# A transformer block on one core: probabilities transposed by DMA, q/k scaling on GpSimd, v bias folded into the projection, x of batch 0 loaded first

**Profiler page.** One profiled execution on the slowest core, in us unless ns is written; L12 is line 12 of the kernel. 1 busy time (PEld: TensorE's weight loads), 2 busy tenths in 40 slices (PEclk: granted clock), 3 DMA queues, 4 the chain that ended last, 5 costly groups with the idle time before them and its releaser, 6 DMA issues.

```text
span 193.4 us, 4375 instructions
## 1 busy us (share of the span) xinstructions
PE 162.0 (84%) x1392; PEld 134.3 (69%) x1392; DVE 147.1 (76%) x530; ACT 127.9 (66%) x339; POOL 102.5 (53%) x202
## 2 busy tenths in 40 slices
PE   0349887757876998799999989989999999999973
PEld 0349644333644865487987878888889989998972
DVE  1370133879999679999999999999999999848241
ACT  3000115559998599498997879999798597845610
POOL 1139766977899968774327636056722433244220
PEclk9999999999999589999999999999999999999999
DMA  6999300000000000000000000000100000000000
GB/s 126 367 431 413 159 0 0 0 3 3 0 2 3 0 0 2 3 0 3 2 0 5 27 3 0 0 5 2 32 0 27 3 27 5 0 29 3 27 27 27
DMA packets 3926, 8.56 MB, mean 44 GB/s; under 512 B 320, under 2 KB 2368, under 8 KB 3392
## 3 DMA queue, kind: packets, MB, share of 16 engines
q1 hardware_dynamic: 3904, 8.29, 11.9%
HBM read 7.24 MB, written 1.05 MB: 43 GB/s over the span
## 4 chain that ended last, share of the span: by engine, by line
DVE 28%; PE 24%; issue 17%; ACT 17%; DMA 5%; POOL 5%; SPq 2%; POOLq 1%; DVEq 0%; ACTq 0%
ACT e L462 7%; DMA wada<-w_ada_dram 5%; PE ps_qk L718 5%; DVE pT_lo L621 5%; DVE ps_u L615 4%; PE ps_f1a L703 4%; PE ps_f L819 3%; PE ps_misc L727 2%; ACT pT_hi L475 2%; POOL u_sq L406 2%; PE ps_u L749 2%; PE ps_misc L689 2%; ACT h1T L423 2%; DVE stack L600 2%; DVE ss L588 2%
## 5 line engine op out<-in xcount | busy, mean ns | idle before, releaser
L462 ACT ACTIVATE e<-ps_u,nmax 128x128 f32<-128x128 f32 x128 | 36.5, 391 | 3.3 <-DVE nmax L615 2.9
L819 PE MATMUL ps_f<-hidT,wfc 128*128 128x128 f32 x256 | 35.7, 279 | 1.0 <-DVE outT L532 1.0
L406 POOL TENSOR_TENSOR u_sq<-u 128x512 f32<-128x512 f32 x16 | 17.5, 1091 | 33.1 <-ACT u L504 33.1
L615 DVE CUSTOM_DVE_ANT_0 ps_u<-ps_u,sm 128x128 f32<-128x128 f32 x128 | 33.0, 322 | 1.8 <-PE ps_u L749 1.8
L819 PEld LDWEIGHTS ps_f<-hidT,wfc 128*128 128x128 f32 x256 | 31.6, 192 | 1.5 <-issue 1.4
L689 PE MATMUL ps_u<-sm,e 128*128 128x128 f32 x128 | 20.7, 286 | 3.8 <-ACT e L462 3.6
L807 PE MATMUL ps_f1a<-h2T,wfc 128*128 128x128 f32 x128 | 21.0, 287 | 1.6 <-ACT h2T L494 0.7
L621 DVE TENSOR_TENSOR pT_lo<-ps_u,pT_hi 128x512 f16<-128x512 f32 x32 | 21.5, 683 | 1.0 <-ACT pT_hi L475 0.8
L475 ACT CAST pT_hi<-ps_u 128x512 f16<-128x512 f32 x32 | 19.6, 617 | 0.8 <-PE ps_u L689 0.5
L807 PE MATMUL ps_f1b<-h2T,wfc 128*128 128x128 f32 x128 | 19.9, 278 | 0.0
L689 PEld LDWEIGHTS ps_u<-sm,e 128*128 128x128 f32 x128 | 14.1, 143 | 8.0 <-ACT e L462 6.8
(11 more groups left out here) (87 smaller groups left out, 368.8 us busy)
## 6 DMA issues: line engine op xcount, KB each, us to landing
wfc<-w_fc_dram SPq DMA_DIRECT2D x2, 1024.0 KB, 14.7
xn<-x_tok_dram SPq DMA_DIRECT2D x4, 256.0 KB, 8.1
wada<-w_ada_dram SPq DMA_DIRECT2D x1, 1024.0 KB, 10.0
xT<-x_T_dram SPq DMA_DIRECT2D x1, 1024.0 KB, 11.8
out_dram<-outT SPq DMA_DIRECT2D x8, 128.0 KB, 2.2
wqkv<-w_qkv_dram SPq DMA_DIRECT2D x1, 768.0 KB, 7.8
wada<-w_ada_dram SPq DMA_DIRECT2D x1, 512.0 KB, 6.4
sm<-small_dram SPq DMA_DIRECT2D x1, 412.0 KB, 3.2
```

Source lines behind the costliest of these rows:

```text
L406: nc.gpsimd.tensor_tensor(u_sq[:, n % 2], u[:, n % 4], u[:, n % 4], ALU.mult).then_inc(sq2_done, 1)
L462: last = nc.scalar.activation(e[:, i % 2, h], ps_u[i % 2][:, h * S:(h + 1) * S], ACT.Exp, scale=-1.0, bias=nmax[:, i % 2, h:h + 1])
L615: last = nc.vector.tensor_tensor_reduce(out=sc, in0=sc, in1=mask, scale=-1.0, scalar=F32_MAX, op0=ALU.add, op1=ALU.min, accum_out=nmax[:, ...
L819: last = nc.tensor.matmul(ps_f2[:, c * S:(c + 1) * S], wfc2[:, m, c * P:(c + 1) * P], hidT[:, b % 2, m], start=(m == 0 and c == 0), stop=( ...
```

**Timings so far.**

| | before |
|---|---|
| time, median of 3 runs | 192.57 us (192.44 to 194.35) |
| profiled execution, its own time | 195.22 us |
| its span in the profile | 193.4 us |
| TensorE (PE) busy | 162.0 us, 84% |
| VectorE (DVE) busy | 147.1 us, 76% |
| ScalarE (ACT) busy | 127.9 us, 66% |
| GpSimd (POOL) busy | 102.5 us, 53% |
| mean granted TensorE clock | 0.982 |

**Task.**

```python
ada = (silu(cond) @ Wada.T + bada).reshape(B, 1, 6, C)
gamma1, gamma2, scale1, scale2, shift1, shift2 = [ada[:, :, i, :] for i in range(6)]
def attn(xin):
    qkv = (xin @ Wqkv.T + concat([q_bias, 0, v_bias])).reshape(B, S, 3, H, D)
    q, k, v = ...
    qn = q / max(norm(q), 1e-12) * exp(min(scale_mul_log, log(100)))
    kn = k / max(norm(k), 1e-12)
    p = softmax(qn @ kn.T + attn_bias)          # each batch and head: 128 x 128
    return (p @ v) @ Wproj.T + bproj
x = x + attn(layernorm(x) * (scale1 + 1) + shift1) * gamma1
h = gelu_tanh((layernorm(x) * (scale2 + 1) + shift2) @ Wfc1.T + bfc1)
x = x + (h @ Wfc2.T + bfc2) * gamma2
```

**Modification.**

- The probabilities stay as they come out of the exponential (e, now three buffers) and are split there into two float16 parts side by side (p16, four buffers). A DMA transpose on SyncE's queue, one for each unit (2 x 4 x 128 x 128 float16), writes pT. The step flip_p leaves TensorE, and the scores' bank is free once the exponential has read it.
- The multiplication of q and k by their norms (unit) goes from VectorE to GpSimd; the normalization of x (norm1) goes from GpSimd to VectorE. The norms (qk_norm) are worked out for groups of one or two batches.
- The v bias is no longer added on VectorE (read_v): it is multiplied by Wproj once and added to the projection's bias. ScalarE reads v out of PSUM.
- ScalarE reads the transposed q and k out of PSUM as 512 int32 in place of 1024 float16.
- The division by the sum of the probabilities (o_div) is done once for each batch in place of twice.
- x of batch 0 is loaded first and alone, the small parameters in two parts; ada:1 stands behind the first qk and v. TensorE runs nine bfloat16 matmuls on a constant (filler) ahead of its first step. All lists are reordered.

```diff
 "PE":
-        ada:0 ada:1 flip_x:0 qk:0 v:0 flip_x:1 flip_x:2 qk:1 v:1 qk:2 flip_x:3 qk:3 v:2 flip_k:0 v:3 flip_q:0
-        flip_x:4 scores:0 scores:1 flip_x:5 qk:4 flip_p:0 flip_p:1 flip_q:1 scores:2 v:4 values:0 flip_k:1
+        ada:0 flip_x:0 vb:0 qk:0 v:0 flip_x:1 ada:1 flip_x:2 qk:1 v:1 qk:2 flip_x:3 qk:3 v:2 flip_k:0 v:3
+        flip_q:0 flip_x:4 scores:0 scores:1 flip_x:5 qk:4 v:4 scores:2 flip_k:1 scores:3 flip_q:1 scores:4
+        flip_k:2 values:0 scores:5 values:1 qk:5 values:2 values:3 scores:6 scores:7 flip_q:2 flip_x:6 flip_o:0
...
 sync:
-            sp.dma_start(sm[:], small).then_inc(small_in, 16)
-            sp.dma_start(xn[:, 0:2, :], x_tok[:, 0:2, :]).then_inc(x_in[0], 16)
+            sp.dma_start(xn[:, 0:1], x_tok[:, 0:1]).then_inc(x_in[0], 16)
+            sp.dma_start(sm[:, early], small[:, early]).then_inc(small_in, 16)
             sp.dma_start(wada[:, 0:4], w_ada[:, 0:4]).then_inc(ada_in[0], 16)
             sp.dma_start(wqkv[:], w_qkv).then_inc(wqkv_in, 16)
...
+                if step == "flip_p":
+                    r = i % PB
+                    sp.wait_ge(p_lo, i + 1)
+                    if i >= PB:
+                        sp.wait_ge(o_ps, i - PB + 1)
+                    sp.dma_start_transpose(out=pT[:, r].rearrange("p t h s -> p (t h) s"),
+                                           in_=p16[:, r].rearrange("p t h s -> p (t h s)")).then_inc(pT_in[r], 16)
...
 gpsimd:
-                elif step == "norm1":
-                    nc.gpsimd.tensor_scalar(xn[:, i], xn[:, i], mv[:, 0, i, 0:1], rstd[:, 0, i:i + 1],
-                                            ALU.subtract, ALU.mult).then_inc(xn_done, 1)
+                elif step == "unit":
+                    pool.wait_ge(qk_rs, QK_OF[i] + 1)
+                    nc.gpsimd.tensor_tensor(
+                        qk[:, i % 4].rearrange("p a h d -> p (a h) d"), qk[:, i % 4].rearrange("p a h d -> p (a h) d"),
+                        qk_y[:, i].unsqueeze(2).broadcast_to([P, 2 * H, D]), ALU.mult).then_inc(qkn, 1)
...
 scalar:
-                elif step == "v_hi":
-                    act.wait_ge(v_done, i + 1)
+                elif step == "read_v":
+                    act.wait_ge(v_ps, i + 1)
...
+                    nc.scalar.copy(v_sb[:, i % 2], v)
+                    nc.scalar.copy(v3[:, i % 4, :, 0:D], v).then_inc(v_hi, 1)
...
-                    nc.scalar.copy(qT[:, i % 4], ps_qk[:, :].bitcast(F16).rearrange("p (j s) -> p j s", s=S)
-                                   ).then_inc(qT_done, 1)
+                    nc.scalar.copy(dst[:, i % 4].rearrange("p j s -> p (j s)").bitcast(I32), ps_qk[:, :].bitcast(I32)
+                                   ).then_inc(done, 1)
...
-                    nc.scalar.copy(pT_hi[:, i % 2], ps_u[i % 2][:, :].rearrange("p (h s) -> p h s", h=UH)).then_inc(p_hi, 1)
+                    nc.scalar.copy(p16[:, i % PB, 0], e[:, i % EB]).then_inc(p_hi, 1)
...
 vector:
-                elif step == "read_v":
-                    dve.wait_ge(v_ps, i + 1)
...
-                elif step == "unit":
-                    dve.wait_ge(qk_rs, i + 1)
...
+                elif step == "norm1":
+                    dve.wait_ge(rstd1, LN1_OF[i] + 1)
+                    nc.vector.tensor_scalar(xn[:, i], xn[:, i], mv[:, 0, i, 0:1], rstd[:, 0, i:i + 1],
+                                            ALU.subtract, ALU.mult).then_inc(xn_done, 1)
...
-                    nc.vector.tensor_tensor(pT_lo[:, i % 2], ps_u[i % 2][:, :].rearrange("p (h s) -> p h s", h=UH),
-                                            pT_hi[:, i % 2], ALU.subtract).then_inc(p_lo, 1)
+                    nc.vector.tensor_tensor(p16[:, i % PB, 1], e[:, i % EB], p16[:, i % PB, 0],
+                                            ALU.subtract).then_inc(p_lo, 1)
...
 tensor:
+            pe.wait_ge(filler_set, 1)
+            for _ in range(FILLS):
+                nc.tensor.matmul(ps_f1[1][:, :], filler[:, 0:P], filler[:], start=True, stop=True)
...
                     if i >= 2:
-                        pe.wait_ge(p_lo, i - 1)
+                        pe.wait_ge(e_done, i - 1)
...
-                elif step == "flip_p":
-                    pe.wait_ge(e_done, i + 1)
-                    for n in range(UH):
-                        last = transpose(ps_u[i % 2][:, n * S:(n + 1) * S], e[:, i % 2, n], ident)
-                    last.then_inc(pT_ps, 1)
...
-                    pe.wait_ge(p_lo, i + 1)
+                    pe.wait_ge(pT_in[i % PB], 16 * (i // PB + 1))
```

More of the change, by code:

```diff
@@ L37 @@
 KH = HID // P
-NPAIR = B // 2
 GT = 4
@@ L42 @@
 NU = B * UB
+PW = D + 1
+VW = 3 * PW
+LN1_GROUPS = ((0,), (1,), (2, 3), (4, 5), (6, 7))
+LN1_OF = {b: g for g, bs in enumerate(LN1_GROUPS) for b in bs}
+QK_GROUPS = ((0,), (1, 2), (3, 4), (5, 6), (7,))
+QK_OF = {b: g for g, bs in enumerate(QK_GROUPS) for b in bs}
+EARLY = 312
 NPART = 4
-VW = 3 * D + 1
+EB = 3
+PB = 4
+FILLS = 9
 LN_EPS = 1e-6
@@ L84 @@
[L84 to L98, removed]
@@ L120 @@
-    "DVE": """
[L121 to L134, removed]
@@ new lines @@
+        flip_q:0 flip_x:4 scores:0 scores:1 flip_x:5 qk:4 v:4 scores:2 flip_k:1 scores:3 flip_q:1 scores:4
+        flip_k:2 values:0 scores:5 values:1 qk:5 values:2 values:3 scores:6 scores:7 flip_q:2 flip_x:6 flip_o:0
+        values:4 qk:6 proj:0 values:5 v:5 flip_k:3 scores:8 scores:9 flip_q:3 values:6 values:7 scores:10
+        flip_x1:0 flip_k:4 flip_x:7 scores:11 flip_o:1 proj:1 flip_h2:0 flip_q:4 scores:12 values:8 flip_x1:1
+        fc1:0 fc1:1 scores:13 v:6 fc1:2 values:9 fc1:3 scores:14 fc1:4 values:10 fc1:5 fc1:6 qk:7 values:11
@@ new lines @@
+        fc1:7 scores:15 scores:16 flip_h2:1 values:12 fc1:8 fc1:9 flip_o:2 values:13 fc1:10 fc1:11 fc2:0 fc2:1
+        proj:2 values:14 fc2:2 fc2:3 fc2:4 flip_k:5 flip_x1:2 fc1:12 fc1:13 fc2:5 values:15 fc2:6 fc1:14 fc1:15
+        flip_h2:2 fc2:7 scores:17 scores:18 fc1:16 fc1:17 fc2:8 values:16 v:7 fc2:9 scores:19 fc2:10 fc2:11
+        flip_o:3 fc1:18 fc1:19 fc2:12 fc2:13 flip_q:5 proj:3 fc2:14 flip_k:6 flip_x1:3 values:17 scores:20
+        scores:21 fc1:20 fc1:21 values:18 fc1:22 fc1:23 fc2:15 flip_q:6 values:19 scores:22 flip_h2:3 fc2:16
@@ new lines @@
+        fc2:17 fc1:24 fc1:25 fc2:18 scores:23 flip_o:4 fc1:26 fc1:27 fc2:19 scores:24 proj:4 flip_k:7 values:20
+        scores:25 flip_x1:4 fc1:28 values:21 fc1:29 fc2:20 fc2:21 fc1:30 values:22 fc1:31 flip_h2:4 scores:26
+        values:23 fc2:22 fc1:32 fc1:33 scores:27 fc2:23 flip_o:5 values:24 fc1:34 fc1:35 proj:5 fc2:24 fc2:25
+        fc2:26 values:25 fc2:27 flip_q:7 fc2:28 fc2:29 scores:28 scores:29 fc2:30 flip_x1:5 fc1:36 fc1:37 fc2:31
+        fc1:38 values:26 scores:30 fc1:39 fc2:32 values:27 flip_h2:5 fc2:33 scores:31 fc1:40 fc1:41 fc2:34
@@ new lines @@
+        flip_o:6 fc2:35 fc1:42 values:28 fc1:43 proj:6 fc2:36 fc2:37 flip_x1:6 values:29 fc1:44 fc1:45 fc2:38
+        fc2:39 values:30 fc1:46 fc1:47 flip_h2:6 values:31 fc2:40 fc2:41 fc1:48 fc1:49 flip_o:7 fc1:50 fc1:51
+        fc2:42 proj:7 fc2:43 fc2:44 flip_x1:7 fc1:52 fc1:53 fc2:45 fc1:54 fc1:55 fc2:46 flip_h2:7 fc2:47 fc1:56
+        fc1:57 fc2:48 fc1:58 fc1:59 fc2:49 fc1:60 fc1:61 fc2:50 fc1:62 fc1:63 fc2:51 fc2:52 fc2:53 fc2:54 fc2:55
+        fc2:56 fc2:57 fc2:58 fc2:59 fc2:60 fc2:61 fc2:62 fc2:63""",
@@ new lines @@
+    "DVE": """
+        stats1:0 norm1:0 ada:0 stats1:1 bias:0 vb:0 stats1:2 norm1:1 stats1:3 norm1:2 norm1:3 read_qk:0 norm1:4
+        stats1:4 norm1:5 sums:0 norm1:6 norm1:7 ada:1 read_qk:1 sums:1 lo_q:0 read_qk:2 lo_k:0 sums:2 read_qk:3
+        sums:3 max:0 max:1 lo_k:1 read_qk:4 lo_q:1 max:2 p_lo:0 p_lo:1 lo_k:2 max:3 max:4 p_lo:2 p_lo:3 max:5
+        o:0 lo_q:2 sums:4 p_lo:4 p_lo:5 read_qk:5 o:1 max:6 o_div:0 max:7 sums:5 p_lo:6 read_qk:6 p_lo:7 lo_k:3
+        o:2 lo_q:3 x1:0 max:8 max:9 o:3 lo_k:4 o_div:1 p_lo:8 stats2:0 lo_q:4 max:10 norm2:0 max:11 p_lo:9 x1:1
+        p_lo:10 max:12 sums:6 stats2:1 p_lo:11 o:4 max:13 p_lo:12 max:14 p_lo:13 read_qk:7 norm2:1 p_lo:14 o:5
+        u_in:0 o_div:2 max:15 hid:0 o:6 u_in:1 max:16 p_lo:15 hid:1 lo_k:5 x1:2 u_in:2 lo_q:5 stats2:2 p_lo:16
+        hid:2 norm2:2 o:7 lo_q:6 o_div:3 out:0 max:17 max:18 u_in:3 sums:7 p_lo:17 hid:3 max:19 p_lo:18 lo_k:6
+        u_in:4 x1:3 p_lo:19 hid:4 o:8 stats2:3 max:20 max:21 norm2:3 out:1 o:9 max:22 p_lo:20 o_div:4 u_in:5
+        max:23 p_lo:21 lo_k:7 max:24 p_lo:22 x1:4 p_lo:23 hid:5 stats2:4 o:10 u_in:6 norm2:4 p_lo:24 max:25
+        hid:6 o:11 u_in:7 o_div:5 p_lo:25 hid:7 out:2 max:26 max:27 u_in:8 lo_q:7 o:12 p_lo:26 hid:8 x1:5
+        p_lo:27 max:28 stats2:5 out:3 max:29 norm2:5 p_lo:28 o:13 max:30 o_div:6 p_lo:29 u_in:9 max:31 hid:9
+        p_lo:30 x1:6 p_lo:31 u_in:10 stats2:6 o:14 hid:10 norm2:6 out:4 o:15 o_div:7 u_in:11 hid:11 x1:7 u_in:12
+        stats2:7 hid:12 norm2:7 out:5 u_in:13 hid:13 u_in:14 hid:14 u_in:15 out:6 hid:15 out:7""",
@@ new lines @@
+    "POOL": """
+        rstd1:0 rstd1:1 rstd1:2 rstd1:3 v_parts:0 rstd1:4 qk_norm:0 unit:0 xg1:0 v_parts:1 xg1:1 qk_norm:1
```

(71 more changed lines are left out.)

199 lines of the change are left out of this document (95 added, 104 removed).

**Predicted.** The prediction took TensorE's order to bound the head and VectorE the middle: 192.6 - 7 (head) - 9 (VectorE) - 2 (division, shorter waits on the scores' banks) = about 175 us, range 166 to 187.

**Effect.** Change in run time: -4.7%.

| | before | after |
|---|---|---|
| time, median | 193.46 us (192.44 to 195.2, 4 runs) | 185.12 us (183.21 to 188.73, 4 runs) |
| ratio, 95% interval | | 0.9527 (0.94 to 0.9655) |
| span in the profile | 193.4 us | 186.9 us |

The change made the kernel 4.7% faster by the ratio, and 8.3 us faster by the medians of all runs. The forecast was 175 us, a gain of 17.6 us: the way was right, and the range of 166 to 187 us held the time, but the gain is about half of what was summed up. Some executions of a kernel are slow, at a lower granted clock, and the ratios leave them out; the profiled execution after (188.73 us, mean clock 0.900, where the other three took 183.21 to 185.59 us at 0.913 to 0.944) is one of them, so that its stretches, above all its head, are longer than usual.

What follows compares the result with a forecast made beforehand.

Steps and rivals of the forecast that it cites:

- The middle: Middle of the kernel: VectorE sets it, TensorE has more room; VectorE's full stretch shrinks by about 9 us.
- smaller things: Division done once a batch and shorter waits on the scores' banks: 2 us off the time.
- The head: Start, on TensorE: first qk at about 13 us, some 9.5 us sooner, ada:1 mostly hidden behind batch 0's norms; 7 us.
- The end: The MLP of the last batches: stays about as it is.
- The risk that was named: SyncE's queue: a DMA transpose occupying it over about 5 us makes the end about 200 us; slower had chance 0.12.

**Why the prediction was right in its way and wrong in its size.**

**The main cause of the measured gain.** The kernel went from 193.46 to 185.12 us by two things in the main. The DMA transposes took 20.7 us of work from TensorE: with 21.2 us of useless TensorE work put back into the changed kernel, it took 190.32 us, so this relief is worth about 5.2 us. (The added work stands ahead of the values and not where the transposes stood.) And the first batch no longer waits behind the second part of the product with Wada (ada:1): that order alone, made in the kernel before, took 189.35 us, 1.9% or about 3.7 us less than before. The two add up to about 9 us where 8.3 were measured; this is a sum of two runs and was not taken in one. The changed kernel with TensorE's load put back (0.983 of the time before) and the kernel before with the new order (0.981) come out alike, so everything else in the change, VectorE's relief and ScalarE's shorter reads of q and k (16.6 to 9.6 us) among it, gave nothing on balance beside that load; these parts were not run one by one. The remainder of the forecast gain, some 9 us, was expected of VectorE in the main, and did not come.

**The middle: the step that failed.** The prediction took VectorE as what sets the middle, TensorE as having more room, and 9 us off VectorE as 9 us off the time, with 2 more for smaller things. The middle got shorter by about 4 us. Two things were wrong in the step.

First, VectorE got much less relief than the sum had. Between the first and the last exponentials its busy time fell from 111.8 to 107.0 us, by 4.8 us, and over the whole span it hardly fell (147.1 and 146.9 us). The scaling of q and k (5.7 us) and the reading of v (3.4 us) did leave, the division and its reciprocal fell from 9.1 to 5.5 us, and the normalization of x came in cheaper than forecast (3.1 us against 4.4). But other instructions grew: the low parts of the probabilities from 21.5 to 24.2 us, the activation's last step from 12.2 to 13.5, the low parts of q and k from 13.5 to 14.5, an earlier step of the activation (u_in) from 11.0 to 11.8. The low parts show why. Before, that instruction read the probabilities from PSUM; after, both of its inputs lie in SBUF. Its durations, minimum, median and maximum in ns, before and after:
```profile
L621 DVE TENSOR_TENSOR pT_lo<-ps_u,pT_hi x32: 675/684/692, 48.6 to 165.1; 128x512 f16<-128x512 f32 x32
```
```profile
L653 DVE TENSOR_TENSOR p<-e,p x32: 676/685/1153, 43.9 to 156.0; 128x512 f16<-128x512 f32 x32
```
The median is the same; only the longest grew. One of the long ones in the timeline after, with what GpSimd ran at the time:
```profile
111.00 1.15 DVE L653 TENSOR_TENSOR p<-e,p 128x512 f16<-128x512 f32 x1
...
110.94 0.68 POOL L402 TENSOR_TENSOR v<-v_mid,v 128x256 bf16<-128x256 f32 x1
111.56 1.49 POOL L441 TENSOR_TENSOR u_sq<-u 128x512 f32<-128x512 f32 x1
```
All of the long ones that stand alone in the timeline, 0.88 to 1.15 us, overlap an instruction of GpSimd, and the DMA is not the reason: without any transposes the mean was still 754 ns. Before, none of the 32 exceeded 692 ns, though many of them overlapped GpSimd too. Not each overlap lengthens VectorE's part: at 108.37 us the low part took 0.68 us, and the GpSimd instruction beside it 1.23 us, where the median of its form is 0.67 us. The Trainium skill says in "SBUF — State Buffer", section "Who interferes with whom", that a VectorE instruction with two SBUF inputs contends with a GpSimd instruction that reads SBUF. The trace agrees, 692 ns at most with one input in PSUM and up to 1153 ns with both in SBUF. So in this kernel work that leaves VectorE for GpSimd, or an input that leaves PSUM for SBUF, comes back in part as waiting that the profile counts as busy.

Second, relief of VectorE was not what the middle wanted. With half of the low parts left out of the changed kernel, VectorE's busy time in the middle fell to 97.8 us of 109.7, and the kernel took 182.51 us: 9 us less work for 2.6 us of time by the medians, 1.7 us by the ratios. The chain of waits then ran through TensorE (31%) and ScalarE (19%) where VectorE had led with 33%. With TensorE's load put back the middle took 114.8 us, as against 114.6 us in the kernel before with its head's order alone changed, though VectorE was busy 105.8 us in it in place of 111.7: as long as TensorE had its old load, VectorE's relief bought nothing there. Between 100 and 120 us of the changed kernel VectorE was full, at 19.8 of 20 us, but over its middle TensorE was busy for 83%, ScalarE for 85% and VectorE for 95%, in lists of a fixed order, and 1 us taken off VectorE gave 0.2 to 0.3 us, and 1 us put onto TensorE cost about 0.25. No single engine set the middle.

TensorE's own relief also came back in part: 20.7 us of transposes left it, but its busy time in the middle fell by 13.5 us only (107.2 to 93.7), at a mean granted clock of 0.91 against 0.97. What the lower clock cost in time stays open: with added matmuls the clock rose to 0.98 in the middle, but the kernel took 184.36 us, the same, and the added work has a price of its own.

**The head: right mechanism, too large a term.** The prediction had the first qk start at about 13 us, 9.5 us sooner, and counted most of ada:1 as hidden behind the norms of batch 0, so that 7 us were gained. With that order alone in the kernel before, the first qk did start at 13.26 us, 9.6 us sooner, but the first exponential came only 4.3 us sooner, and the time fell by about 3.7 us. ada:1 was not hidden: the lists put the scaling and the split of batch 0 behind steps of batch 1 that wait for its qk, and on TensorE this qk stands behind the 4.2 us of ada:1. It ended at 27.8 us in place of 32.3, 4.6 us sooner, 3.62 us long at a granted clock of 0.57 (25 to 30 us) where it took 1.88 us before at 1.00. In the changed kernel the first exponential comes about 13.5 to 14 us behind the end of this qk as well: 41.17 behind 27.3 us in the profiled execution, 37.51 behind 23.5 us without transposes. So the whole of its head, with x of batch 0 loaded first and the constants' matmuls, can come 8 us sooner at the first exponential; what that is worth beyond the 3.7 us of the order was not measured, and the end takes part of it back. Moving batch 0 ahead in the lists brought the first exponential to 34.98 us and the time to 191.82 us: the wait lies in the order, but it can't be taken out for one batch alone.

**The end: taken as unchanged.** It grew by 2.2 us, from 30.8 to 33.0 us from the start of the last unit's exponentials on. The DMA's latency is not the reason, since the end was 33.0 us without transposes as well. TensorE has 27.1 us of work there against 26.2 before, and is busy in all of 160 to 170 us; that the lists leave more of the MLP to the end is read from this, and was not tried.

**The risk that was named.** The prediction's way to a slower time was a transpose that holds the queue for over 5 us. It held SyncE for 1.23 us in the median, 1.97 us at most, and landed after 3.1 us, and with no transposes the kernel took 184.43 us, the same as with them.

**What to carry to other kernels.**

An engine that is 95% busy is not thereby the limit: here, with three engines 83 to 95% full and in written orders, taking 9 us off the fullest gave about 2 us, while TensorE's relief of 21 us was worth 5.2. Price a relief by asking which engine takes over, and before moving work to GpSimd or an input from PSUM to SBUF, look at what VectorE runs at that time: two SBUF inputs beside GpSimd made a 0.69 us instruction last up to 1.15 us. An early first step is a gain only as far as the lists take it up: with the order of the head alone, 9.6 us at the first qk were 4.3 us at the first exponential and about 3.7 us in the end, since the step that was moved back still stood ahead of what batch 0 waited for.
